# An attention layer's queries and keys laid out by group, its values' bias once per bank, three mixing products ahead, and ramp and square on ScalarE

## The chip, the cores and the metric

The kernel runs on one core of a Trainium2 chip. The metric is the device time of one execution in microseconds (us). The engines of a core work side by side, each through its own list of instructions in order: PE (TensorE) multiplies matrices into eight PSUM banks, DVE (VectorE), ACT (ScalarE) and POOL (GpSimd) work element by element, and SP issues the DMA transfers. They wait for one another by semaphores.

## The reference

The program adds four blocks to a stream `x` of 16 sequences of 128 tokens of 128 features: a mixture of experts that feeds an attention layer, a quantised feed-forward layer, a retention layer behind a mixing matrix, and a second mixture that feeds an attention whose projections are themselves mixtures. The change touches the first attention and the preparation of the mixing matrix. In the attention the 16 sequences are the positions and the 128 tokens of each the items of the batch, so each item attends over 16 positions; they fill one chunk (CHUNK is 64), and the reference's term between chunks is zero. Cut to what matters:

```python
xn = (q - mu) / sqrt(var + EPS) * ln_g + ln_b
u = silu(xn @ Wu.T + bu)
v = silu(xn @ Wv.T + bv)
base = silu(xn @ Wb.T + bb)
quad_q, quad_k = rope(base * qqw + qqb), rope(base * qkw + qkb)
quad_qk = einsum('bgne,bgme->bgnm', quad_q, quad_k)
kernel = where(causal, square(relu(quad_qk / CHUNK + bias)), 0.0)
quadratic = einsum('bgnm,bgme->bgne', kernel, v)
out = (u * quadratic) @ Wo.T + bo + shortcut
...
w_bot = einsum('bg,got->bot', y, weight * mask)     # the mixing matrix of a later block
```

## The kernel before

The program is written out by hand, engine by engine, in the functions `tensor`, `scalar`, `vector`, `gpsimd` and `sync`; the order of the lines is the order on each engine. `q.wait_ge(name, n)` holds the engine until the signal `name` has been raised n times, `.then_inc(S(name), 1)` raises it. LANES says which signals share a semaphore.

The 2048 tokens are columns, features are partitions. Position l (0 to 15) of item s (0 to 127) is column 128 l + s. For the attention the columns are seen as 16 m + t: group t gathers the 8 items with s mod 16 = t at all 16 positions, 128 places m, and a mask keeps a product within its item and causal. Groups are taken in four chunks of four, so a chunk fills a bank of 4 x 128 columns.

- PE, L527 to L539: the values, eight banks of two groups. Each half of a bank is three products of 256 columns (weights and activations split in two float16 parts) and one product of 3 rows (`ON3`, `BV3`) that adds the bias.
- POOL, L1848, and DVE, L1426: the rotation. POOL writes `base * cos + ...` for queries into QQ and for keys into QK, DVE adds the swapped half times sine in place, 16 operations each of 128 columns, one for a position. The columns stay 128 l + s.
- PE, L546: keys times queries, one product for each group. Both operands are read through `qqv` and `qkv`, views in which a group's 128 columns lie 16 elements, 64 bytes, apart.
- DVE, L1435 and L1438, four chunks in turn: the product over 64 plus the masked bias (signal `kadd`), then ramp and square in one operation (signal `k`).
- PE, L567: values times that, two banks a chunk. DVE, L1444: times U, read and written 64 bytes apart (signal `g`). PE, L575: the projection, which waits for all eight of them, and DVE, L1448, the sum with the stream.
- Between these PE makes eight products of 256 columns for the mixing matrix (L552, function `wbot`), in banks 0 and 1 in turn, and ACT evicts each to WBOT (L970). ACT also makes float16 copies of weights for the feed-forward layer (L959, FW16) and, in `c2_hi` (L948, L950), scales and rounds eight pieces of the second mixture's weights.
- Much earlier, in the loop over the experts, DVE splits the bias into three float16 parts (L1276, L1279) and builds the operand of the bias product (L1285, L1288), in step 32 of that loop. Next to them stand the experts' own operations on DVE, L1357 and L1363, whose results PE takes at L443.

Of the kernel before, what the change touches and what calls it, by code (L numbers as in the profile page):

```python
# [58 lines left out]
    (("ret_a", 1), ("fw_hi", 3), ("wbot", 8), ("l16", 4), ("sig_gates", 1), ("sigmoid", 4), ("sig_top", 2), ("gated16", 3), ("z", 4), ("x5", 4), ("qv_out", 8)),  # L59
# [4 lines left out]
    (("gated", 48), ("weff", 4), ("sin", 32), ("fw_lo", 3), ("k", 4), ("g", 8), ("x1", 4), ("l_max", 4), ("l_lo", 4),  # L64
# [48 lines left out]
def program(nc, A, out):  # L113
    with ExitStack() as ctx:
# [35 lines left out]
        BV3 = sb("BV3", [3, 4, 256], BF16)  # L150
# [130 lines left out]
        qqv = QQ.rearrange("p (m t) -> p t m", t=16)  # L281
        qkv = QK.rearrange("p (m t) -> p t m", t=16)
        KT = BASE.rearrange("p (t n) -> p t n", t=16)
        PROJ = {"base": (512, "bb", BASE), "u0": (0, "bu0", U0), "u1": (128, "bu1", U1)}
# [96 lines left out]
        def tensor(e):  # L381
# [146 lines left out]
            for t2 in range(8):  # L528
                bk = t2 % 4
                if t2 == 5:  # L530
                    for i in range(3):
                        turn_ffn(i)
                q.wait_ge(*(("ret_a", 1) if t2 == 0 else ("xg", 4) if t2 == 1 else ("weff", 4) if t2 < 4 else ("v", t2 - 3)))
                for h in range(2):
                    o = BK[bk][:, 256 * h:256 * h + 256]
                    for n, (wp, xp) in enumerate(SPLIT):
                        e.matmul(o, xnv[xp][:, 2 * t2 + h, :], AW16[:, wp, 256:512], start=(n == 0), stop=False)
                    t = e.matmul(o, ON3[:, :], BV3[:, 3, :], start=False, stop=True)
                t.then_inc(S("vmm"), 1)  # L539

# [7 lines left out]
            def wbot(o):  # L548
                q.wait_ge("l1p", 1)
                q.wait_ge("prep", PREP["kr"])  # L550
                q.wait_ge(*(("wbot", o - 1) if o >= 2 else ("kadd", 4)))
                e.matmul(BK[o % 2][:, 0:256], L1W[:, 128 * o:128 * o + 128], KRF, start=True, stop=True).then_inc(S("wbotmm"), 1)  # L552

            for c in range(4):
                for o in ((), (), (0, 1, 2), (3, 4, 5))[c]:
                    wbot(o)
                for ch in range(2):
                    bk = 2 + 2 * (c % 2) + ch
                    q.wait_ge("k", c + 1)
                    q.wait_ge("v", 8)  # L560
                    if c < 2:
                        q.wait_ge("u1", 2)
# [6 lines left out]
            for o in (6, 7):  # L569
                wbot(o)  # L570
# [276 lines left out]
        def scalar(e):  # L847
# [104 lines left out]
            for t2 in range(8):  # L952
                q.wait_ge("vmm", t2 + 1)
                q.wait_ge("var", 4)
                e.activation(VT[:, 2 * t2:2 * t2 + 2, :], BK[t2 % 4][:, :].rearrange("p (t f) -> p t f", t=2), ACT.Silu, scale=1.0 / AS).then_inc(S("v"), 1)
            for i in range(3):
                q.wait_ge("fwt", i + 1)
                rows = BK[4 + i][:, 0:384].rearrange("p (k n) -> p k n", k=3)
                e.activation(FW16[:, 0, 3 * i:3 * i + 3, :], rows, ACT.Copy, scale=WS).then_inc(S("fw_hi"), 1)  # L959
            q.wait_ge("pk2", 16)  # L960
            for dst, src, scale in ((ATT16[0], ATT[:, 2, :], AWS), (WV16[0], pk2("Wv1"), WS)):
                q.wait_ge("ret_a", 1)
                e.activation(dst, src, ACT.Copy, scale=scale).then_inc(S("mix_hi"), 1)
            for b in range(12, 16):
                c2_hi(b)

            def wbot(o):
                q.wait_ge("wbotmm", o + 1)
                q.wait_ge("sin", 32)
                e.activation(WBOT[:, :].rearrange("p (b o j) -> p b o j", b=16, o=8)[:, :, o, :],  # L970
                             BK[o % 2][:, 0:256].rearrange("p (b j) -> p b j", b=16), ACT.Copy).then_inc(S("wbot"), 1)

            for o in range(8):
                wbot(o)
                if o % 2:
                    c2_hi(4 + o // 2)
# [152 lines left out]
        def vector(e):  # L1129
# [141 lines left out]
            def prep_bv():  # L1271
# [13 lines left out]
                ts(BV3[:, 3, :], BV3[:, 0, :], idt[0:3, 0:1], None, ALU.mult).then_inc(prep.next(), 1)  # L1285
                for i in (1, 2):
                    then(prep)
                    stt(BV3[:, 3, :], BV3[:, i, :], idt[0:3, i:i + 1], BV3[:, 3, :], ALU.mult, ALU.add).then_inc(prep.next(), 1)  # L1288
# [141 lines left out]
            for c in range(4):  # L1430
# [6 lines left out]
                q.wait_ge("kadd", c + 1)  # L1437
                stt(kt, kt, 0.0, kt, ALU.max, ALU.mult).then_inc(S("k"), 1)  # L1438
# [636 lines left out]
```

## Time and profile before

| | us |
|---|---|
| median of 3 timed runs | 491.59 |
| lowest and highest of them | 490.78, 491.62 |
| the profiled execution, its own time | 490.49 |
| its span, first to last instruction | 488.7 |
| PE busy | 438.8 |
| DVE busy | 410.8 |
| ACT busy | 244.6 |
| POOL busy | 62.7 |

A row of a timeline shows when an instruction, or a run of like instructions on one engine, starts and how long it lasts, and in brackets how long the engine had nothing to do before it and whose result ended that. A float32 product appears as two records. Records of PE overlap, so the pace of a run is read from the distance of starts.

### The profile page before, as it was taken

How to read it: one execution, taken by the hardware profiler on the slowest of the kernel's cores; microseconds unless marked ns; L12 is line 12 of the kernel's file. 1: busy time of each engine (PE TensorE's matmuls, PEld its weight loads, DVE VectorE, ACT ScalarE, POOL GpSimd, SP SyncE). 2: the span in 40 equal slices, each digit the busy share in tenths (PEclk: the TensorE clock that was granted, in tenths of full speed). 3: DMA queues.
4: the chain of work that ended last, by engine and by line, in shares of the span. 5: the costliest groups of instructions: out<-in, count | busy, mean ns of one | idle time of the engine just before them, and what ended most of it. 6: DMA issues, size and time to landing. Idle time of an engine off the chain costs nothing.

```text
span 488.7 us, 9719 instructions
## 1 busy us (share of the span) xinstructions
PE 438.8 (90%) x3791; PEld 304.3 (62%) x3791; DVE 410.8 (84%) x919; ACT 244.6 (50%) x446; POOL 62.7 (13%) x77
## 2 busy tenths in 40 slices
PE   8999999998899989401899899999999999999997
PEld 6447999987358754100279876667656666655676
DVE  6997889777797659999876689986998999989786
ACT  5976555473856629895655554336224222423110
POOL 0007000000590705500081000000000000000000
PEclk9999999999999999855999998999999999999999
DMA  8979997950560003403330016545863000000000
GB/s 271 352 303 392 386 382 301 372 240 23 150 173 1 1 0 129 130 0 129 130 98 1 1 43 221 170 178 180 280 237 97 7 12 7 5 7 7 6 7 28
DMA packets 24629, 66.71 MB, mean 137 GB/s; under 512 B 3108, under 2 KB 6567, under 8 KB 24455
## 3 DMA queue, kind: packets, MB, share of 16 engines
q1 hardware_dynamic: 24144, 65.98, 37.7%
q8 instruction: 30, 0.49, 0.4%
q10 hardware_dynamic: 438, 0.11, 0.1%
q14 instruction: 17, 0.13, 0.1%
HBM read 38.68 MB, written 1.18 MB: 82 GB/s over the span
## 4 chain that ended last, share of the span: by engine, by line
PE 25%; DVE 25%; issue 4%; ACT 1%; DVEq 0%
PE bk L758 8%; DVE XT L1741 6%; DVE X L1729 4%; PE bk L766 4%; DVE RA L1769 4%; PE bk L803 3%; PE bk L625 2%; DVE RA L1548 1%; DVE WK L1590 1%; PE bk L778 1%; PE bk L634 1%; PE bk L668 1%; PE bk L685 1%; DVE QS L1456 1%; PE bk L694 1%
## 5 line engine op out<-in xcount | busy, mean ns | idle before, releaser
L758 PE MATMUL bk<-X,RB 128*128 128x512 f16 x384 | 94.6, 383 | 0.6 <-DVE X L1729 0.4
L1061 ACT ACTIVATE X<-RA 128x512 f16<-128x512 f32 x64 | 40.3, 630 | 100.9 <-DVE RA L1769 84.7
L1741 DVE SCALAR_TENSOR_TENSOR XT<-bk,WK,XT 128x128 f32<-128x128 f32 x192 | 67.0, 349 | 5.4 <-issue 0.2
L758 PEld LDWEIGHTS bk<-X,RB 128*128 128x128 f16 x384 | 37.0, 98 | 42.3 <-DVE X L1729 1.6
L766 PEld LDWEIGHTS bk<-RB,X 128*128 128x128 f16 x768 | 48.4, 98 | 15.4 <-issue 0.6
L766 PE MATMUL bk<-RB,X 128*128 128x128 f16 x768 | 53.5, 220 | 0.0
L1729 DVE TENSOR_TENSOR X<-RA,X 128x512 f16<-128x512 f32 x64 | 43.9, 685 | 1.1 <-ACT X L1061 1.1
L899 ACT ACTIVATE WK<-bk 128x512 f32<-128x512 f32 x48 | 28.6, 595 | 27.5 <-PE bk L414 21.9
L803 PE MATMUL bk<-RB,RA 128*128 128x512 f16 x144 | 38.8, 379 | 0.9 <-DVE RA L1786 0.9
L1357 DVE SCALAR_TENSOR_TENSOR RB<-WK,WCOL,bk 128x512 f32<-128x512 f32 x32 | 23.7, 744 | 10.0 <-ACT WK L899 10.0
L414 PE MATMUL bk<-X,RC 128*128 128x128 f16 x480 | 29.7, 219 | 0.0
L1363 DVE TENSOR_TENSOR RB<-RB 128x512 f16<-128x512 f32 x36 | 25.7, 715 | 3.9 <-ACT RB L909 3.6
L414 PEld LDWEIGHTS bk<-X,RC 128*128 128x128 f16 x480 | 27.9, 98 | 0.9
L909 ACT ACTIVATE RB<-RB 128x512 f16<-128x512 f32 x36 | 22.4, 623 | 5.2 <-DVE RB L1357 5.0
L409 PE MATMUL bk<-X,STG 128*128 128x512 f16 x96 | 22.9, 379 | 0.5 <-DVE X L1171 0.4
L1456 DVE TENSOR_REDUCE QS<-RA 128x1 f32<-128x512 f32 (+2 forms) x28 | 22.4, 836 | 0.1
L588 PE MATMUL bk<-PK1T,QS 128*128 128x128 f32 x5 | 1.9, 384 | 20.5 <-DVE QS L1459 20.5
L1848 POOL TENSOR_SCALAR RA<-RA,ROPE 128x128 f32<-128x128 f32 x16 | 9.4, 586 | 81.4 <-ACT RA L929 81.4
L409 PEld LDWEIGHTS bk<-X,STG 128*128 128x128 f16 x96 | 9.2, 97 | 16.1 <-issue 5.2
L443 PE MATMUL bk<-RB,RC 128*128 128x128 f16 x240 | 16.6, 219 | 2.0 <-DVE RB L1363 2.0
L803 PEld LDWEIGHTS bk<-RB,RA 128*128 128x128 f16 x144 | 12.6, 98 | 7.3 <-DVE RA L1786 1.3
L1867 POOL TENSOR_TENSOR RB<-X,RB 128x1024 f16<-128x1024 f32 x8 | 17.1, 2132 | 0.7
(345 smaller groups left out, 887.3 us busy)
## 6 DMA issues: line engine op xcount, KB each, us to landing
RC<-RA SPq DMA_DIRECT2D x20, 768.0 KB, 5.2
STG<-RA SPq DMA_DIRECT2D x8, 768.0 KB, 5.3
RC<-expert_weights SPq DMA_DIRECT2D x22, 256.0 KB, 6.2
RC<-in_wx SPq DMA_DIRECT2D x7, 768.0 KB, 8.2
X<-in_w SPq DMA_DIRECT2D x8, 512.0 KB, 3.5
RA<-RA SPq DMA_DIRECT2D x4, 768.0 KB, 5.0
STG<-expert_weights SPq DMA_DIRECT2D x12, 256.0 KB, 6.5
QT<-expert_weights SPq DMA_DIRECT2D x8, 256.0 KB, 4.6
```

The source lines that it names most:

```text
L409: t = e.matmul(bank[:, :], W16[:, o:o + 128], X16[:, xp, cc(a)], start=(n == 0), stop=(n == 2))
L414: t = e.matmul(bank[:, bb_(jj)], w[:, o:o + 128], X16[:, xp, bb_(a)], start=(n == 0), stop=(n == 2))
L758: t = e.matmul(BK[m][:, :], P16[:, wp, wo:wo + 128], ZH[:, n % 4, xp, :], start=(e1 == 0 and i == 0), stop=(e1 == 15 and i == 2))
L766: t = e.matmul(BK[2][:, bb_(b)], ZH[:, n % 4, xp, bb_(b)], P16[:, wp, wo:wo + 128], start=(e1 == 0 and b == 0 and i == 0), stop=(e1 == 15 ...
L803: t = e.matmul(bank_o(n)[:, :], OT16[:, xp, bb_(4 * c + b)], P16[:, wp, 6144 + 512 * g:6656 + 512 * g], start=(i == 0), stop=(i == 2))
L899: e.activation(ge[u % 3], pair(k)[0][:, :], ACT.Gelu_apprx_tanh, scale=1.0 / WS).then_inc(S("gelu"), 1)
L1061: e.activation(ZH[:, r, 0, :], zf[r], ACT.Copy).then_inc(S("z_hi"), 1)
L1357: stt(hf[u % 3], ge[u % 3], w, pair(k)[1][:, :], ALU.mult, ALU.mult).then_inc(S("gated"), 1)
L1363: tt(H16[:, u % 3, 1, :], hf[u % 3], H16[:, u % 3, 0, :], ALU.subtract).then_inc(S("h_lo"), 1)
L1456: return red(dst, src, X_AX, ALU.max, apply_absolute_value=True)
L1729: tt(ZH[:, n % 4, 1, :], zf[n % 4], ZH[:, n % 4, 0, :], ALU.subtract).then_inc(S("zlo"), 1)
L1741: stt(XT[:, bb_(t_)], bank_o(n)[:, bb_(i)], RW[:, t_, e1:e1 + 1], XT[:, bb_(t_)], ALU.mult, ALU.add).then_inc(S("acc"), 1)
```

## The change

- The rotated queries and keys go to new places, QQG and QKG, in which a group's 128 columns lie in one piece. The addition of the sine part on DVE reads as before and writes its 128 results into 8 places of each of 16 groups: from one result to the next the group changes, 128 elements (512 bytes) further. PE's views of them are in one piece.
- The bias of the values is added by one product of 3 rows and 512 columns, ahead of the six others of a bank. Its operand, BVD, holds the bias twice, so the three DVE operations that build it write 512 columns.
- Three of the eight mixing products stand right behind the values on PE, ahead of keys times queries, in banks 7, 2 and 3; two ahead of the third chunk's products with V, two ahead of the fourth's, one behind. Product 5 waits until product 3 is evicted, 6 for 4, 7 for 5.
- Ramp and square leave DVE and are two ACT operations in place. In LANES the signals `k` and `wbot` get semaphores of their own.

In the order of PE, from the values' last bias product to the projection, before (RA and WK are keys, queries and V; RB alone is a mixing product):

```order
L538 MATMUL bk<-BV,ON 128x256
L546 MATMUL bk<-RA,X 128x128 x16
L567 MATMUL bk<-RA,WK 128x128 x16
L552 MATMUL bk<-RB 128x256 x3
L567 MATMUL bk<-RA,WK 128x128 x8
L552 MATMUL bk<-RB 128x256 x3
L567 MATMUL bk<-RA,WK 128x128 x8
L552 MATMUL bk<-RB 128x256 x2
L575 MATMUL bk<-RA,PK0T 128x512 x8
```

and now, from the values' last bank on:

```order
L538 MATMUL bk<-BVD,ON 128x512
L542 MATMUL bk<-AW,WBOT 128x256 x6
L549 MATMUL bk<-RB 128x256 x3
L559 MATMUL bk<-RA,RB 128x128 x16
L574 MATMUL bk<-RA,WK 128x128 x16
L549 MATMUL bk<-RB 128x256 x2
L574 MATMUL bk<-RA,WK 128x128 x8
L549 MATMUL bk<-RB 128x256 x2
L574 MATMUL bk<-RA,WK 128x128 x8
L549 MATMUL bk<-RB 128x256
L581 MATMUL bk<-RA,PK0T 128x512 x8
```

Three mixing products moved from behind the second chunk to the front; products 3 and 4 took their place, and 5 and 6 stand ahead of the fourth chunk.

On ACT, from FW16 (FW) to the first evictions of mixing products (WBOT), before; RC is a piece of weights, scaled and then rounded:

```order
L959 ACTIVATE FW<-bk 128x384 x3
L963 ACTIVATE AW<-ATT 128x128
L963 ACTIVATE AW<-PK2T 128x128
L948 ACTIVATE RC<-RC 128x512
L950 ACTIVATE RC<-RC 128x512
...
L970 ACTIVATE WBOT<-bk 128x16x16 x2
L948 ACTIVATE QT<-QT 128x512
```

and now, from the first three evictions to the fourth and fifth (L981 is the ramp, L983 the square; each pair of them and of L954, L956 stands four times):

```order
L965 ACTIVATE WBOT<-bk 128x16x16 x3
L973 ACTIVATE FW<-bk 128x384 x3
L977 ACTIVATE AW<-ATT 128x128
L977 ACTIVATE AW<-PK2T 128x128
L981 ACTIVATE RA<-RA 128x512
L983 ACTIVATE RA<-RA 128x512
...
L954 ACTIVATE RC<-RC 128x512
L956 ACTIVATE RC<-RC 128x512
...
L965 ACTIVATE WBOT<-bk 128x16x16 x2
L954 ACTIVATE QT<-QT 128x512
```

Three evictions moved ahead of FW16, and the four ramps and squares stand between FW16 and the four scalings, which the fourth eviction is still behind.

The diff, cut to what the text speaks of:

```diff
-        BV3 = sb("BV3", [3, 4, 256], BF16)
+        BV3 = sb("BV3", [3, 3, 256], BF16)
+        BVD = sb("BVD", [3, 2, 256], BF16)
...
-        qqv = QQ.rearrange("p (m t) -> p t m", t=16)
-        qkv = QK.rearrange("p (m t) -> p t m", t=16)
+
+        QQG, QKG = big(0), RB[:, 0:2048]
+        qqv, qkv = (x.rearrange("p (t m) -> p t m", t=16) for x in (QQG, QKG))
+        qqn, qkn = (x.rearrange("p (t m) -> p m t", t=16) for x in (QQG, QKG))
         KT = BASE.rearrange("p (t n) -> p t n", t=16)
+        BK_M = [BK[i] for i in (7, 2, 3, 1, 0, 1, 0, 1)]
...
+                e.matmul(BK[bk][:, :], ON3[:, :], BVD[:, :, :].rearrange("p a n -> p (a n)"), start=True, stop=False, skip_group_check=True)
                 for h in range(2):
                     o = BK[bk][:, 256 * h:256 * h + 256]
                     for n, (wp, xp) in enumerate(SPLIT):
-                        e.matmul(o, xnv[xp][:, 2 * t2 + h, :], AW16[:, wp, 256:512], start=(n == 0), stop=False)
-                    t = e.matmul(o, ON3[:, :], BV3[:, 3, :], start=False, stop=True)
+                        t = e.matmul(o, xnv[xp][:, 2 * t2 + h, :], AW16[:, wp, 256:512], start=False, stop=(h == 1 and n == 2), skip_group_check=True)
                 t.then_inc(S("vmm"), 1)
+
+            def wbot(o):
+                q.wait_ge("l1p", 1)
+                q.wait_ge("prep", PREP["kr"])
+                q.wait_ge(*(("u1", 4), ("v", 7), ("v", 8), ("kadd", 4), ("kadd", 4), ("wbot", 4), ("wbot", 5), ("wbot", 6))[o])
+                e.matmul(BK_M[o][:, 0:256], L1W[:, 128 * o:128 * o + 128], KRF, start=True, stop=True).then_inc(S("wbotmm"), 1)
+
+            for o in range(3):
+                wbot(o)
...
             for c in range(4):
-                for o in ((), (), (0, 1, 2), (3, 4, 5))[c]:
+                for o in ((), (), (3, 4), (5, 6))[c]:
                     wbot(o)
...
+            for o in range(3):
+                wbot(o)
             for i in range(3):
                 q.wait_ge("fwt", i + 1)
...
+            for c in range(4):
+                kt = KT[:, 4 * c:4 * c + 4, :]
+                q.wait_ge("kadd", c + 1)
+                e.activation(kt, kt, ACT.Relu).then_inc(S("ramp"), 1)
+                q.wait_ge("ramp", c + 1)
+                e.activation(kt, kt, ACT.Square).then_inc(S("k"), 1)
             for b in range(12, 16):
                 c2_hi(b)
...
-            for o in range(8):
+            for o in range(3, 8):
                 wbot(o)
-                if o % 2:
-                    c2_hi(4 + o // 2)
+                if o > 3:
+                    c2_hi(o)
...
-                ts(BV3[:, 3, :], BV3[:, 0, :], idt[0:3, 0:1], None, ALU.mult).then_inc(prep.next(), 1)
+                twice = [BV3[:, i, :].unsqueeze(1).to_broadcast([3, 2, 256]) for i in range(3)]
+                ts(BVD[:, :, :], twice[0], idt[0:3, 0:1], None, ALU.mult).then_inc(prep.next(), 1)
                 for i in (1, 2):
                     then(prep)
-                    stt(BV3[:, 3, :], BV3[:, i, :], idt[0:3, i:i + 1], BV3[:, 3, :], ALU.mult, ALU.add).then_inc(prep.next(), 1)
+                    stt(BVD[:, :, :], twice[i], idt[0:3, i:i + 1], BVD[:, :, :], ALU.mult, ALU.add).then_inc(prep.next(), 1)
...
-                for i, (o, dst) in enumerate(((0, QQ), (4, QK))):
+                for i, (o, src, dst) in enumerate(((0, QQ, qqn), (4, QK, qkn))):
                     for l in range(4 * c, 4 * c + 4):
                         q.wait_ge("cos", 2 * l + i + 1)
-                        stt(dst[:, bb_(l)], BSW[:, bb_(l)], ROPE[:, o + 1, l:l + 1], dst[:, bb_(l)], ALU.mult, ALU.add).then_inc(S("sin"), 1)
+                        a, b = (x[:, bb_(l)].rearrange("p (m t) -> p m t", t=16) for x in (BSW, src))
+                        stt(dst[:, 8 * l:8 * l + 8, :], a, ROPE[:, o + 1, l:l + 1], b, ALU.mult, ALU.add).then_inc(S("sin"), 1)
...
-                q.wait_ge("kadd", c + 1)
-                stt(kt, kt, 0.0, kt, ALU.max, ALU.mult).then_inc(S("k"), 1)
```

## Rows read from the trace of the kernel before

**Rows 1.** of the page: span, and busy tenths of PE in 40 slices
```profile
span 488.7 us, 9719 instructions
PE   8999999998899989401899899999999999999997
```

**Rows 2.** busy times, 150 to 157 us: us, PE, PEld, DVE, ACT, POOL (instructions), PEclk, DMA, GB/s
```profile
150.00:157.00 7.00, 7.00 (x33) 6.76 (x32) 5.13 (x9) 6.43 (x14) 0.00 (x0) 1.00 0.01 2
```

**Rows 3.** timeline of PE: start us, us, engine line op out<-in xcount [idle before <-releaser]
```profile
138.30 0.52 PE L537 MATMUL bk<-AW,WBOT 128*128 128x256 f16 x3 [0.82 <-ACT ATT L945]
138.75 0.28 PE L538 MATMUL bk<-BV,ON 3*128 3x256 bf16 x1
138.96 0.55 PE L537 MATMUL bk<-AW,WBOT 128*128 128x256 f16 x3
150.33 7.29 PE L546 MATMUL bk<-RA,X 128*128 128x128 f32 x32
157.45 3.75 PE L567 MATMUL bk<-RA,WK 128*128 128x128 f32 x32
161.04 1.77 PE L552 MATMUL bk<-RB 128*128 128x256 f32 x6
169.19 7.13 PE L575 MATMUL bk<-RA,PK0T 128*128 128x512 f32 x16 [0.34 <-DVE RA L1444]
237.98 8.12 PE L625 MATMUL bk<-RA,FW 128*128 128x512 f16 x36 [1.33 <-DVE RA L1563]
```

**Rows 4.** DVE: source views of L1426, L1444 (ns min/median/max, first, last start), then the timeline
```profile
L1426 DVE SCALAR_TENSOR_TENSOR RA<-RA,ROPE x16: 342/346/375, 140.0 to 147.5; 128x128 f32<-128x128 f32 x16
L1444 DVE TENSOR_TENSOR RA<-RA,bk x8: 1032/1070/1093, 159.0 to 168.1; 128x512 f32<-128x512 f32 x8
147.78 1.13 DVE L1426 SCALAR_TENSOR_TENSOR X<-RA,ROPE,X 128x128 f32<-128x128 f32 x4
151.45 1.49 DVE L1419 SCALAR_TENSOR_TENSOR FW<-bk,FW 128x384 f16<-128x384 f32 x3 [2.54 <-ACT FW L959]
153.57 0.69 DVE L1438 SCALAR_TENSOR_TENSOR RA<-RA 128x512 f32<-128x512 f32 x1
158.39 0.69 DVE L1438 SCALAR_TENSOR_TENSOR RA<-RA 128x512 f32<-128x512 f32 x1
167.13 2.01 DVE L1444 TENSOR_TENSOR RA<-RA,bk 128x512 f32<-128x512 f32 x2 [1.38 <-PE bk L567]
```

**Rows 5.** timeline of ACT around the scalings
```profile
150.93 1.25 ACT L959 ACTIVATE FW<-bk 128x384 f16<-128x384 f32 x3
152.44 0.65 ACT L948 ACTIVATE RC<-RC 128x512 f32<-128x512 f32 x1
153.12 0.63 ACT L950 ACTIVATE RC<-RC 128x512 f16<-128x512 f32 x1
153.66 0.61 ACT L948 ACTIVATE RC<-RC 128x512 f32<-128x512 f32 x1
161.67 0.82 ACT L970 ACTIVATE WBOT<-bk 128x256 f32<-128x256 f32 x2 [4.36 <-PE bk L552]
```

**Rows 6.** timeline of DVE, 76 to 80 us, in the experts' stage
```profile
76.78 0.41 DVE L1279 TENSOR_TENSOR BV<-BV 3x256 f32<-3x256 f32 x1
77.44 0.21 DVE L1281 TENSOR_SCALAR ON<-ONES 3x128 bf16<-3x128 f32 x1
77.68 0.27 DVE L1285 TENSOR_SCALAR BV<-BV,PK1T 3x256 bf16<-3x256 bf16 x1
77.99 0.98 DVE L1288 SCALAR_TENSOR_TENSOR BV<-BV,PK1T 3x256 bf16<-3x256 bf16 x2
78.90 0.73 DVE L1357 SCALAR_TENSOR_TENSOR RB<-WK,WCOL,bk 128x512 f32<-128x512 f32 x1
79.56 0.67 DVE L1363 TENSOR_TENSOR RB<-RB 128x512 f16<-128x512 f32 x1
```

**Rows 7.** timeline of PE beside it
```profile
80.29 0.84 PE L443 MATMUL bk<-RB,RC 128*128 128x128 f16 x12 [0.55 <-DVE RB L1363]
```

More of the change, by code:

```diff
@@ L58 @@
     (("gelu", 48), ("u0", 4), ("v", 8), ("lora", 4), ("ff", 24), ("up16", 3), ("o16", 12), ("x3", 4), ("su", 16), ("z_hi", 64)),
-    (("ret_a", 1), ("fw_hi", 3), ("wbot", 8), ("l16", 4), ("sig_gates", 1), ("sigmoid", 4), ("sig_top", 2), ("gated16", 3), ("z", 4), ("x5", 4), ("qv_out", 8)),
+    (("ret_a", 1), ("fw_hi", 3), ("l16", 4), ("sig_gates", 1), ("sigmoid", 4), ("sig_top", 2), ("gated16", 3), ("z", 4), ("x5", 4), ("qv_out", 8)),
     (("aw_hi", 1), ("xn_hi", 4), ("sig16", 5), ("vv", 4), ("sqr", 4), ("exp", 16)),
@@ L62 @@
     (("x_hi", 4), ("wt16", 1), ("wts0", 1), ("wts", 3), ("ot_hi", 3)),
-    (("gated", 48), ("weff", 4), ("sin", 32), ("fw_lo", 3), ("k", 4), ("g", 8), ("x1", 4), ("l_max", 4), ("l_lo", 4),
+    (("gated", 48), ("weff", 4), ("sin", 32), ("fw_lo", 3), ("g", 8), ("x1", 4), ("l_max", 4), ("l_lo", 4),
      ("ff_max", 24), ("gate16", 4), ("gated_ff", 5), ("ot_ff", 4), ("o_lo", 12), ("x2", 4), ("pp", 4), ("w2", 2), ("weighed", 64), ("zw", 16)),
@@ L547, in tensor @@
                 t.then_inc(S("kmm"), 1)
[L548 to L552, printed above, removed]
             for c in range(4):
-                for o in ((), (), (0, 1, 2), (3, 4, 5))[c]:
+                for o in ((), (), (3, 4), (5, 6))[c]:
                     wbot(o)
@@ L561, in tensor @@
                     if c < 2:
-                        q.wait_ge("u1", 2)
+                        q.wait_ge("wbot", 3)
                         q.wait_ge("fw_lo", 3)
@@ L568, in tensor @@
                     t.then_inc(S("gmm"), 1)
-            for o in (6, 7):
-                wbot(o)
+            wbot(7)
             for c in range(4):
@@ L955, in scalar, with wbot @@
                 e.activation(VT[:, 2 * t2:2 * t2 + 2, :], BK[t2 % 4][:, :].rearrange("p (t f) -> p t f", t=2), ACT.Silu, scale=1.0 / AS).then_inc(S("v"), 1)
+            def wbot(o):
+                q.wait_ge("wbotmm", o + 1)
+                q.wait_ge("vmm", 8)
+                e.activation(WBOT[:, :].rearrange("p (b o j) -> p b o j", b=16, o=8)[:, :, o, :],
+                             BK_M[o][:, 0:256].rearrange("p (b j) -> p b j", b=16), ACT.Copy).then_inc(S("wbot"), 1)
+            for o in range(3):
+                wbot(o)
             for i in range(3):
@@ L963, in scalar @@
                 e.activation(dst, src, ACT.Copy, scale=scale).then_inc(S("mix_hi"), 1)
+            for c in range(4):
[4 more added lines that the diff above has]
+                e.activation(kt, kt, ACT.Square).then_inc(S("k"), 1)
             for b in range(12, 16):
                 c2_hi(b)
[L967 to L971, printed above, removed]
-            for o in range(8):
+            for o in range(3, 8):
                 wbot(o)
-                if o % 2:
-                    c2_hi(4 + o // 2)
+                if o > 3:
+                    c2_hi(o)
             for c in range(4):
```

## The prediction, made before the changed kernel ran

> **What bounds the kernel now.** I read the page first, for the span and the 40 slices [rows 1]. The attention layer lies at 118 to 190 us, and its middle, which the change rewrites, at 138 to 170. Page part 4, the chain, does not reach back so far, so the rest comes from the timelines of PE, DVE and ACT in that stretch, read side by side. The reader is to see that in 150 to 157 us PE is busy without a gap [rows 2], and that PE's rows from 150.33 to 169.19 follow one another with no idle time in front until the last [rows 3]. PE is the bound there, and the longest block is the 16 products of keys and queries (L546, 32 records, two for each float32 product): 157.45 - 150.33 = 7.12 us. The same form, 128x128 float32, takes 161.04 - 157.45 = 3.59 us at L567 [rows 3]. The difference is how the operands lie: at L546 both are read with 64 bytes between neighbours, at L567 in one piece. DVE rotates (L1426, 16 operations on queries and 16 like them on keys) from 140.0 until 147.78 + 1.13 = 148.91, then waits 2.54 us for ACT's first FW16 [rows 4]. ACT does four of its eight scalings (L948, L950) and waits 4.36 us for PE [rows 5]. The stretch ends where the output projection (L575) begins, at 169.19, behind DVE's last product with U [rows 3, 4]; from there one engine hands to the next, and I take what is gained at 169.19 to last to the end.
>
> **The bias, prepared twice as wide.** Three DVE operations at 77.68 to 78.97 go from 256 to 512 columns [rows 6]. A two-operand DVE operation takes 0.41 us for 256 columns and 0.67 for 512 [rows 6], so 0.26 each for the two at L1288. The one at L1285 takes 0.27 against 0.21 for 128 columns at L1281, some 0.1 more. Together 0.6 us (bounds 0.3, if the second half streams at L1285's rate, and 0.8). Far ahead of attention, but not free: right behind them stand L1357 and L1363, and PE waits at 80.29, idle 0.55 us, for just this L1363 [rows 6, 7]. After it PE is full to about 115 us [rows 1]. So +0.6 us is handed on to everything later.
>
> **The bias product once per bank.** A half bank takes 138.96 - 138.30 = 0.66 to 0.69 us [rows 3]. Its three products of 256 columns are worth 0.11 each (36 products of 512 columns in 8.12 us, 0.226 each [rows 3]), so the 3-row bias with the pauses around it costs 0.36. Eight of 16 go, and the eight left are 0.11 longer: 8 x (0.36 - 0.11) = 2.0 us. PE ends this part at 150.33 + 0.6 - 2.0 = 148.9. In front of the key products come three mixing products, 1.6 us for three [rows 3] and the third behind the last Silu; PE is free at 150.5.
>
> **The rotation, written by group.** These 32 operations are the same, but each result now lands 512 bytes from its neighbour. Nothing in the trace writes so; the nearest row is L1444, which reads and writes U with 64 bytes between neighbours: 1.03 to 1.09 us for 512 columns against 0.69 for L1438 [rows 4], 0.34 more, 0.085 for 128 columns. Bounds: nothing, if the strided write hides behind the 0.35 us that one operation takes now, and 0.117, if the time of its columns doubles as PE's pace does between L567 and L546 [rows 3]: 0.69 us for 512 columns and 0.34 for 128 make 0.35/384 = 0.91 ns a column, 0.117 us for 128. I take 0.085, from the only strided DVE row: 32 x 0.085 = 2.7 us. The rotation then ends at 148.91 + 0.6 + 2.7 = 152.2, later than PE is free (150.5), and the key products start there, 1.9 us later than before. What the bias product saved becomes idle time on PE.
> The Trainium skill's page "Vector Engine (DVE) Microarchitecture Reference", section 5.2, gives 1.05 ns a column for streams in one piece and 1.71 for a destination that hops 4 KiB at each element; by that the sum stays, since 128 x 0.66 ns is the 0.085 of the row.
>
> **From there to the projection.** Step by step, with durations of the rows. DVE's three FW16 remainders take 1.49 us [rows 4] and still stand ahead of the first sum: 152.1 to 153.6. Their input is there: ACT ends the last Silu at 149.9, three evictions of 0.41 at 151.1, FW16 (1.25) at 152.2 [rows 5]. The key products run beside that at L567's pace, 0.9 us a chunk. Two are done at 154.0, the other two need the bank of the sums, 154.2 and 154.9. PE ends them at 156.0; before it was 157.45.
>
> The sums (0.69) come at 154.2, 154.9, 156.0, 156.9. Ramp and square leave DVE, four times 0.69 [rows 4], and become two passes on ACT. The nearest pair is L948 and L950, 0.65 and 0.63 us, the next pair 1.22 us later [rows 5] and 1.18 in the later ones. So chunks are ready at 155.5, 156.7, 157.9 and 159.05. Before, the last was ready at 158.39 + 0.69 = 159.08 [rows 4]: three and a half microseconds less on PE, and the last chunk is no earlier. PE does two chunks with V at 156.0 to 159.6, mixing products 3 and 4 to 160.4, third chunk to 162.2 (1.79 each).
>
> Then the new wait. Product 5 writes the bank of product 3, which ACT has to evict, and on ACT the eviction of 3 stands behind the squares and behind four pairs of scalings: 159.0 + 4 x 1.18 = 163.7. Queued behind product 5 on PE are product 6, the fourth chunk and the projection. In the kernel before these pairs ran at 152.44 to 157.3, while ACT had nothing else [rows 5]. Evictions end at 164.1 and 164.4, PE has idled 1.9 us, product 5 and 6 run to 165.1 and the fourth chunk's last record ends at 167.0. DVE's last two products take 2.01 us and end 1.15 us behind PE's last record [rows 4]: 168.2. The projection starts there: 169.19 - 168.2 = 1.0 us earlier.
>
> The profiled execution took 490.49 us around a span of 488.7 [rows 1]; less 1.0 it is 489.5. The median of the three timed runs is 491.59, 1.1 above it, so a median of timed runs comes to 490.6, the time I predict.
>
> A rule speaks against one edit: "ScalarE: Activation LUTs", Rules for kernel authors, in the Trainium skill tells to do relu, max and mul on VectorE, not ScalarE. The row agrees in that one 0.69 us DVE operation is replaced by 1.28 us on ACT. Had it stayed on DVE, the last square would come at 158.9, the scalings would be over by 157.5 and PE would not idle for ACT; DVE would then end its products at 166.7, 2.4 us ahead of before instead of 1.0.
>
> **Rivals.**
> 1. One of the two DVE prices falls away. If the strided write costs nothing, the start is set by ACT's FW16 instead (first remainder at 151.4), 0.7 us earlier: 489.9. If PE regains the 0.6 us before attention: 490.0. For it: PE had idle time at about 118 us. Against it: that idle time is itself a wait for DVE.
> 2. Slower, by the strided write alone. It sits ahead of everything, so each 0.01 us on one of the 32 costs 0.32. The gain is gone at 0.085 + 1.0/32 = 0.115 us, and it is a loss of over 0.2% from 0.146. At twice what the U products show, 0.17 to 0.19, the rotation ends 2.7 to 3.4 us later still: 493.3 to 494.0, say 493.8. For it: 512 bytes is not 64, and only a write is moved. Against it: L1444 pays for two strided streams, here there is one. The same page of the Trainium skill has 2.50 ns a column for a destination stepping by 24 words, which would be this rival; no run here shows such a step.
> 3. The change does not do what it says: key products keep 0.22 us a record because they are the first float32 block, not because of the stride. Then they end at 159.3, the last square comes 2.5 us later and all behind it: 493.1. Against it stands L567, whose operands differ in nothing but layout.
>
> **How the numbers follow.** A measurement of this kernel tells 0.2%, 1.0 us, from no change. Forecast: 0.55, own range 489.9 to 491.3; half of that is over 1.0 us faster, half within. Rival 1: 0.22, nearly all faster. Rival 2: 0.13. Rival 3: 0.04. The rest, 0.06, is mixed. Faster 0.275 + 0.20 = 0.47; slower 0.17; no change 0.36. The range goes from 489.2 (both prices gone is 489.3) to 492.4, part of the way into rivals 2 and 3.
>
> **What would show it.** Right: PE's bias rows eight, of 512 columns, and its part 2.0 us shorter; L546's successor at 0.11 us a record; rotation at 0.43 us (now 0.35) a piece; PE idle about 2 us ahead of the fifth chunk's mixing product with ACT as releaser; the projection at 168.2. Wrong: rotation at 0.35 or over 0.5; no idle time behind L1288's wider successors at 80 us beyond the 0.55; or a projection that starts earlier than 167.5, which would mean that ACT's scalings did not hold PE up.

## The result, and the profile after

The changed kernel takes 488.72 us (median of 5 runs, 488.39 to 489.81); the kernel before, timed beside it, 491.21 (490.35 to 491.62). The ratio is 0.9958, with an interval of 0.9941 to 0.9975: faster by 2.5 us, 0.5%. Forecast were 490.6 us and a gain of 1.0, with a range from 489.2: the direction held, the size did not. The profiled execution took 488.41 us around a span of 486.5 (before: 490.49 and 488.7).

The page's span and PE's 40 slices, and then the busy times of 150 to 157 us, as in [rows 1, 2]:

```profile
span 486.5 us, 9707 instructions
PE   8999999998899889302799999999999999999997
```

```profile
150.00:157.00 7.00, 5.81 (x52) 5.62 (x51) 5.05 (x8) 5.82 (x13) 0.00 (x0) 1.00 0.00 1
```

The slices look alike. In the stretch PE was busy without a gap before; now it works 5.81 of 7.00 us and gets 52 instructions done instead of 33. PE is no longer the bound there. The timeline of PE after, which answers to [rows 3]:

```profile
138.63 0.37 PE L538 MATMUL bk<-BVD,ON 3*128 3x512 bf16 x1 [0.82 <-ACT ATT L951]
...
148.51 1.55 PE L549 MATMUL bk<-RB 128*128 128x256 f32 x6
149.89 1.95 PE L559 MATMUL bk<-RA,RB 128*128 128x128 f32 x16
153.03 2.05 PE L559 MATMUL bk<-RA,RB 128*128 128x128 f32 x16 [1.19 <-DVE RA L1451]
154.92 3.74 PE L574 MATMUL bk<-RA,WK 128*128 128x128 f32 x32
158.49 1.03 PE L549 MATMUL bk<-RB 128*128 128x256 f32 x4
159.36 1.95 PE L574 MATMUL bk<-RA,WK 128*128 128x128 f32 x16
162.91 1.13 PE L549 MATMUL bk<-RB 128*128 128x256 f32 x4 [1.60 <-ACT WBOT L965]
...
167.03 5.42 PE L581 MATMUL bk<-RA,PK0T 128*128 128x512 f32 x12 [0.78 <-DVE RA L1458]
```

The values' part lasts 148.51 - 138.63 = 9.88 us (before 150.33 - 138.30 = 12.03). The key products (L559) run at the pace of L574, half in one go and half after the sums have freed their banks. PE idles 1.60 us ahead of mixing product 5. The projection starts at 167.03 instead of 169.19: 2.16 us earlier, and the span is 2.2 shorter, so what is gained there does last to the end. (Of the 2.16, 0.22 is a head start of this execution, see the end of this section; 1.94 is the change's.) DVE and ACT after, answering to [rows 4, 5]: two rows of source views (ns min/median/max, first and last start), the timeline of DVE, that of ACT:

```profile
L1442 DVE SCALAR_TENSOR_TENSOR RA<-RA,ROPE x16: 406/436/466, 140.4 to 147.9; 128x128 f32<-128x128 f32 x16
L1458 DVE TENSOR_TENSOR RA<-RA,bk x8: 1028/1078/1136, 156.0 to 165.9; 128x512 f32<-128x512 f32 x8
```

```profile
148.15 1.20 DVE L1442 SCALAR_TENSOR_TENSOR RB<-RA,ROPE,X 128x128 f32<-128x128 f32 x4
150.89 1.49 DVE L1434 SCALAR_TENSOR_TENSOR FW<-bk,FW 128x384 f16<-128x384 f32 x3 [1.55 <-ACT FW L973]
...
164.97 2.01 DVE L1458 TENSOR_TENSOR RA<-RA,bk 128x512 f32<-128x512 f32 x2 [2.49 <-PE bk L574]
```

```profile
149.20 1.28 ACT L965 ACTIVATE WBOT<-bk 128x256 f32<-128x256 f32 x3
150.38 1.25 ACT L973 ACTIVATE FW<-bk 128x384 f16<-128x384 f32 x3
...
157.76 0.61 ACT L954 ACTIVATE RC<-RC 128x512 f32<-128x512 f32 x1
...
162.49 0.64 ACT L965 ACTIVATE WBOT<-bk 128x256 f32<-128x256 f32 x2
```

One rotation operation lasts 0.436 us now (0.346 before), and yet the 32 are over at 148.15 + 1.20 = 149.35, 9.0 us behind their first (140.35), where before they took 8.9 (140.03 to 148.91). Then DVE waits 1.55 us for ACT's first FW16. On ACT that stands behind the last Silu and three evictions; behind the squares come the four pairs of scalings, and behind these the eviction that PE waits for. Upstream, DVE and PE after, answering to [rows 6, 7]:

```profile
77.46 0.34 DVE L1300 TENSOR_SCALAR BVD<-BV,PK1T 3x512 bf16<-3x512 bf16 x1
77.84 1.51 DVE L1303 SCALAR_TENSOR_TENSOR BVD<-BV,PK1T,BVD 3x512 bf16<-3x512 bf16 x2
```

```profile
80.67 0.84 PE L447 MATMUL bk<-RB,RC 128*128 128x128 f16 x12 [1.15 <-DVE RB L1378]
```

PE's idle time there is 1.15 us instead of 0.55. This execution was 0.22 us ahead until then (80.67 - 80.29 = 0.38, less the 0.60), which is why attention begins only 0.33 later.

### The profile page after: what moved, and what is told of

It reads as the page before. It is cut to its first block, busy times and chain, and to the rows that moved or that the text cites. A ratio compares the mean times of both kernels' runs of the same rounds, so it can differ in the third digit from the quotient of the medians.

```text
span 486.5 us, 9707 instructions
## 1 busy us (share of the span) xinstructions
PE 433.6 (89%) x3783; PEld 301.2 (62%) x3783; DVE 408.8 (84%) x915; ACT 249.1 (51%) x454; POOL 63.4 (13%) x77
## 3 DMA queue, kind: packets, MB, share of 16 engines
HBM read 38.68 MB, written 1.18 MB: 82 GB/s over the span
## 4 chain that ended last, share of the span: by engine, by line
PE 25%; DVE 25%; issue 4%; ACT 1%; DVEq 0%
PE bk L764 8%; DVE XT L1755 6%; DVE X L1743 4%; PE bk L772 4%; DVE RA L1783 4%; PE bk L809 3%; PE bk L631 2%; DVE RA L1562 1%; DVE WK L1604 1%; PE bk L784 1%; PE bk L640 1%; PE bk L674 1%; PE bk L691 1%; DVE QS L1470 1%; PE bk L700 1%
## 5 line engine op out<-in xcount | busy, mean ns | idle before, releaser
L447 PEld LDWEIGHTS bk<-RB,RC 128*128 128x128 f16 x240 | 14.2, 98 | 4.7 <-DVE RB L1378 2.9
```

What stands on the lines that cost most here:

```text
L447: t = e.matmul(bank[:, bb_(a % 4)], w[:, o:o + 128], H16[:, u % 3, xp, bb_(jj)], start=(j == 0 and jj == 0 and n == 0), stop=(j == 1 and j ...
```

## The experiments

Two questions stood after the result. Why did a write with 512 bytes between neighbours, which makes one operation 0.09 us longer, cost the row of 32 nothing? And what sets the time now, part by part? Starts are compared within one execution where executions differ upstream, by the first mixing product (L549, 148.51 in the changed kernel).

**1. The U products split.** The even half reads with 64 bytes between neighbours, the odd half writes so.

```
-  tt(uv, uv, BK[...], ALU.mult)
+  flat = (QKG, QQG)[ch][:, cc(c)].rearrange("p (t m) -> p t m", t=4)
+  to, of = ((flat, uv), (uv, flat))[ch]
+  tt(to, of, BK[...], ALU.mult)
```

> Reads the price of a strided stream on DVE at 512 columns, read apart from write. The U products of the even half read U with 64 bytes between neighbours and write in one piece elsewhere; those of the odd half read in one piece elsewhere and write U with 64 bytes between neighbours (so the products with U are not the reference's). Now each does both and takes 1.00 to 1.05 us, against 0.69 in one piece. Theory R (a strided read is what costs, a strided write is free): even about 1.03, odd 0.69. Theory W (the forecast: the write costs): even 0.69, odd 1.03. Theory H (each costs at 512 columns, and in the rotation's 128-column operations it hides under a fixed part): both between, about 0.86 or both 1.03. The time of the whole is of no interest.

Measured, in the timeline of DVE (even, odd, even, odd):

```profile
156.23 1.05 DVE L1460 TENSOR_TENSOR RB<-RA,bk 128x512 f32<-128x512 f32 x1 [0.20 <-PE bk L574]
157.20 1.05 DVE L1460 TENSOR_TENSOR RA<-RA,bk 128x512 f32<-128x512 f32 x1
158.08 1.03 DVE L1460 TENSOR_TENSOR RB<-RA,bk 128x512 f32<-128x512 f32 x1
159.02 1.05 DVE L1460 TENSOR_TENSOR RA<-RA,bk 128x512 f32<-128x512 f32 x1
```

A strided stream on either side makes the operation nearly as long as on both (1.03 to 1.05 against 1.08), so theories R and W fall as they stood. The distance of the starts differs: 0.97 and 0.94 behind one that reads strided, 0.88 behind one that writes strided. That second number is no slower than PE delivers (0.89, experiment 3), so here the write is not seen to hold up the next operation; how much faster than 0.88 it could go is not shown.

**2. The rotation with strided reads.** GpSimd writes its half by group, so DVE reads one of its two operands at 512 bytes; queries are also written so, keys in one piece.

```
+  a = BSW[:, bb_(l)].rearrange("p (m t) -> p m t", t=16)
+  b = (qqn, qkn)[i][:, 8 * l:8 * l + 8, :]
+  to = b if i == 0 else QK[:, bb_(l)].rearrange("p (m t) -> p m t", t=16)
```

> The rotation's 32 operations in two kinds: the GpSimd engine writes its half of the rotation by group, so that DVE's 16 on queries read and write with 512 bytes between neighbours, and its 16 on keys read with 512 bytes and write in one piece (the key products then read the keys at 64 bytes, as the kernel before did). Now all 32 read in one piece, write strided, and take 0.32 us. Theory R: the strided read costs 0.085 each, so 0.41 for both kinds. Theory W: 0.41 for queries and 0.32 for keys. Theory H (short operations hide it): 0.32 to 0.33 for both. A second size theory, S (64 bytes cost, 512 don't): also 0.32 for both, told from H only by the U products.

The 0.32 us in the text above is a quarter of a row of four (1.29 us); a single operation of the changed kernel lasts 0.436. The timeline of DVE, queries and keys in turn, at a time when GpSimd is done:

```profile
150.47 1.54 DVE L1444 SCALAR_TENSOR_TENSOR RA<-RA,ROPE 128x128 f32<-128x128 f32 x4
151.91 1.48 DVE L1444 SCALAR_TENSOR_TENSOR X<-RA,ROPE,RB 128x128 f32<-128x128 f32 x4
153.30 1.49 DVE L1434 SCALAR_TENSOR_TENSOR FW<-bk,FW 128x384 f16<-128x384 f32 x3
```

Four operations take 1.44 and 1.39 us from start to start, whether they write strided or in one piece: 0.36 and 0.35 each, where the changed kernel has 0.26 (148.15 to 149.35, four of them, the last 0.41 long). The strided read costs 0.10, and the strided write nothing to speak of. Theory H, that short operations hide both, falls for the read. The strided write shows in the duration of one (0.436 - 0.346 = 0.090) and not in the distance. The Trainium skill's "Vector Engine (DVE) Microarchitecture Reference", section 5.2, gives 1.05 ns a column in one piece and 1.73 or 1.71 with a source or a destination that hops 4 KiB at every element: worked out for 128 columns, an estimate of 0.087 and 0.084. The trace agrees for the read's distance (0.10) and the write's duration (0.09); the distance behind a write, 0.26 as without, differs.

The same run (its span is 491.4 us) shows two things more. The busy times of PE in two stretches, its row of key products, and that of their weight loads (PEld) from 157.3 on:

```profile
153.80:157.20 3.40, 3.40 (x17) 0.53 0.01 2
157.60:160.40 2.80, 2.80 (x15) 1.00 0.00 0
```

```profile
153.45 7.24 PE L559 MATMUL bk<-RA,X 128*128 128x128 f32 x32 [3.04 <-DVE X L1444]
157.34 3.15 PEld L559 LDWEIGHTS bk<-RA,X 128*128 128x128 f32 x14
```

Here the queries lie in one piece and only the keys, which are the operand that PE loads as weights, lie 64 bytes apart. At a granted clock of 1.00, from 157.6 on, a record still takes 0.22 us, as with both strided: the keys alone are enough for the slow pace, and their loads last 0.31 us where the changed kernel's last 0.19. What strided queries alone would cost was not run. And PE, kept waiting 3.04 us by the late rotation, was granted 0.53 of its clock from 153.8 to 157.2, though it was at work again from 153.45; a record took 0.22 us at that clock too.

**3. The two strides swapped.** The rotation writes at 64 bytes, the U products work in one piece.

```
+  stt(dst.rearrange("p (m t) -> p t m", t=16)[:, l, :], BSW[:, bb_(l)], ..., src[:, bb_(l)], ...)
...
+  a, b = (x[:, 512 * c:512 * c + 512].rearrange("p (t m) -> p t m", t=4) for x in ((QKG, QQG)[ch], U[ch]))
+  tt(a, b, BK[...], ALU.mult)
```

> The two strides swapped: the rotation's 32 results of 128 columns land 64 bytes apart instead of 512 (in another order than the key products expect), and the eight U products of 512 columns read and write in one piece elsewhere (so the output is not the reference's). The runs before this one showed that a strided write makes one rotation operation 0.08 us longer, 0.43 for 0.35, and does not delay the next, whose start stays 0.26 to 0.31 us behind, while a strided read spaces the starts by 0.36 to 0.44. Theory H (a strided write's extra time is a tail beside which the next operation begins, up to about 0.1 us; with 512 columns the tail is four times longer and shows): the starts of the rotation stay at 0.26 to 0.31 here too, and the U products in one piece start 0.60 apart, as L1451's, for 0.97 to 1.00 strided. Rival S (only the 64-byte step costs): the rotation's starts go to 0.36 or more. Rival V (the U products are slow for another reason than their strides): they keep 0.95 to 1.0. The time of the whole is of no interest.

The timeline of DVE:

```profile
148.38 1.21 DVE L1441 SCALAR_TENSOR_TENSOR RB<-RA,ROPE,X 128x128 f32<-128x128 f32 x4
...
156.27 0.69 DVE L1458 TENSOR_TENSOR RB<-RA,bk 128x512 f32<-128x512 f32 x1 [0.20 <-PE bk L574]
157.16 0.69 DVE L1458 TENSOR_TENSOR RA<-RA,bk 128x512 f32<-128x512 f32 x1 [0.20 <-PE bk L574]
```

The rotation keeps its pace at 64 bytes too: 1.21 for four, as at 512. Rival S falls. The U products last 0.69 in one piece, so rival V falls; but their starts are 0.89 apart instead of the 0.60 expected, since they now wait for PE each time. That leaves one half of theory H open: whether with 512 columns the longer tail of a strided write would hold the next operation up can't be read from these runs, as PE's pace covers it.

**4. The forecast's case, made real.** All 32 operations read and write strided, so the rotation really is later.

```
+  b = (qqn, qkn)[i][:, 8 * l:8 * l + 8, :]
+  stt(b, a, ROPE[:, o + 1, l:l + 1], b, ALU.mult, ALU.add)
```

> All 32 rotation operations read and write with 512 bytes between neighbours; the rest is the changed kernel. Theory R: 32 x 0.085 = 2.7 us, the rotation ends at about 152.1 instead of 149.4, DVE's FW16 remainders start there instead of at 150.9, and the whole is 1.2 us longer: 489.9. That is also the case the forecast was made for, so the projection should then start at about 168.2. Theories H and S: no change, 488.7, unless the GpSimd engine gets slower by its strided write (0.59 us each now; DVE has to wait from about 0.66 on).

The ratio to before is 1.0039 (1.0009 to 1.0068), median 492.1, span 491.2: slower than the kernel before, and 2.2 us over theory R's 489.9. DVE's FW16 remainders start at 153.07 (expected 152.1: GpSimd's strided writes take 0.93 where they took 0.58, and with both engines at work DVE's starts are 0.41 apart), but the projection comes at 171.15. PE's timeline, and its busy times in two stretches (us, PE busy, PEclk, DMA, GB/s):

```profile
153.23 6.51 PE L559 MATMUL bk<-RA,RB 128*128 128x128 f32 x32 [3.15 <-DVE RB L1443]
```

```profile
150.00:152.00 2.00, 0.07 (x1) 1.00 0.00 0
152.00:158.00 6.00, 4.77 (x22) 0.50 0.00 1
```

PE sat idle for 3.15 us, the granted clock fell to 0.50, the lower of its two levels (1.2 GHz), and the key products took 0.213 us from start to start instead of 0.111: most of what the new layout brings was lost again at that clock.

**5. The gap filled.** The same kernel; PE repeats mixing product 2 six times in the gap, and ACT makes FW16 ahead of its evictions.

```
+  for _ in range(6 if o == 2 else 0):
+      e.matmul(BK_M[o][:, 0:256], L1W[...], KRF, start=True, stop=True)
```

> The kernel with strided reads and writes in the rotation once more, in which PE was idle for 3.15 us ahead of the key products, the granted clock fell to 0.50 from 152.0 to 158.5 us, and a key product took 0.213 us instead of 0.111. Now PE multiplies mixing product 2 six times more in that gap (the same result again), and ACT makes FW16 ahead of its evictions, so that the extra products delay nothing that DVE waits for. Theory C (idle time took the clock): the clock stays at 1.00, a key product takes 0.11 us, the last pair ends at 157.1, the projection starts at 169.2 instead of 171.15: 2.0 us less than that kernel's 492.1, so 490.1. Rival (the key products are slow because of where their operands lie or what else runs): 0.21 us a record as there, 171.1, 492.1.

PE's timeline and its busy times:

```profile
149.36 2.84 PE L550 MATMUL bk<-RB 128*128 128x256 f32 x12
...
153.39 4.05 PE L561 MATMUL bk<-RA,RB 128*128 128x128 f32 x32 [0.75 <-DVE RB L1445]
169.38 4.13 PE L583 MATMUL bk<-RA,PK0T 128*128 128x512 f32 x9 [0.78 <-DVE RA L1461]
```

```profile
152.00:158.00 6.00, 5.25 (x42) 1.00 0.00 1
```

With useless work in the gap the clock stays at 1.00, all 32 records take 4.05 us instead of 6.51, and the projection starts at 169.38 instead of 171.15; the span is 489.2 instead of 491.2. Theory C holds in the trace. From DVE's first FW16 remainder to the projection it is now 169.38 - 153.23 = 16.15 us, where experiment 4 took 171.15 - 153.07 = 18.08: the forecast's chain (16.1) behind a late rotation, and 1.9 us more with the lower clock. The timed median fell less, to 491.66 (ratio 1.0015, 0.9989 to 1.0042), and its interval and that of experiment 4 overlap, so by time alone the two are not told apart (the profiled execution of experiment 4 was 1.0 us above its median, this one 0.6 below). The Trainium skill's "TensorE: Matmul & The Clock Gate", Part 1, tells that the array's clock is halved when it idles; the trace agrees, with 0.50 behind 3.15 us of idle time in experiment 4 and 1.00 behind 1.19 and 1.60 in the changed kernel.

**6. The old layout alone.** `qqv, qkv` and the rotation's destination as before, all else as changed.

> Queries and keys back in the old order (rotation written in one piece, key products reading both operands at 64 bytes), all else as changed. The start of the key products hardly moves (149.9), since ACT's FW16 and not the rotation sets DVE's first sum; the products take 0.22 us a record instead of 0.11 and end at about 157.0, DVE's last sum at 157.9 instead of 156.0, ACT's last square at 159.3 instead of 157.85, so 1.45 us longer: 490.2. Rival: the gain comes from the layout almost whole (2.4 us, back to 491.1), because later waits stack up behind it. Rival: nothing, 488.7, if ACT's scalings set the end anyway.

The timeline of PE:

```profile
149.77 7.09 PE L559 MATMUL bk<-RA,X 128*128 128x128 f32 x32
...
168.10 4.13 PE L581 MATMUL bk<-RA,PK0T 128*128 128x512 f32 x9 [0.77 <-DVE RA L1457]
```

Median 490.30, ratio 1.0003 (0.9977 to 1.0028), span 487.7: 1.2 us over the changed kernel's. From the first mixing product (148.38) to the projection it takes 19.72 us instead of 18.52, so 1.20 longer; expected were 490.2 and 1.45. The first rival's 2.4 us falls by this trace; the timed ratio, whose interval is 2.5 us wide, does not tell the two apart, and speaks only against the second rival, 488.7.

**7. The bias product per half bank.**

```
-  e.matmul(BK[bk][:, :], ON3[:, :], BVD[...], start=True, stop=False, ...)
+      t = e.matmul(o, ON3[:, :], BVD[:, 0, :], start=False, stop=True)
```

> Bias prepared 256 columns wide and multiplied in once per half bank, as in the kernel before; all else as changed. Upstream DVE gets 0.6 us back (PE's idle time at about 80 us 0.55 instead of 1.15), and the values' part on PE is 2.0 us longer. My theory now: what the bias product saves is not lost as idle time on PE, since the last Silu, and behind it ACT's FW16, which sets DVE's first sum, comes 2.0 us earlier by it. So without it: -0.6 + 2.0 = 1.4 us later, DVE's FW16 remainders at 152.3 instead of 150.89, projection at 168.4, 490.1. Rival (the forecast's): PE's saving is hidden behind the rotation, only the 0.6 remains: 488.1.

The timelines of PE and of DVE:

```profile
80.29 0.84 PE L447 MATMUL bk<-RB,RC 128*128 128x128 f16 x12 [0.55 <-DVE RB L1377]
...
168.91 4.56 PE L581 MATMUL bk<-RA,PK0T 128*128 128x512 f32 x10 [0.80 <-DVE RA L1457]
```

```profile
152.74 1.49 DVE L1433 SCALAR_TENSOR_TENSOR FW<-bk,FW 128x384 f16<-128x384 f32 x3 [3.73 <-ACT FW L973]
```

Median 490.53, ratio 0.9995 (0.9978 to 1.0013): without this one edit no gain is left that stands clear of the noise. FW16 and the projection come 1.85 and 1.88 us later, and DVE waits 3.73 for ACT. The values' part lasts 150.35 - 138.30 = 12.05 us instead of 9.88, and from the mixing products to the projection it is 18.56 us, as in the changed kernel (18.52). The forecast's sentence that the saving "becomes idle time on PE" is refuted: through the last Silu and FW16 it reaches the end.

**8. The bias prepared narrow, read twice.** One product per bank, `BVD[:, 0, :].unsqueeze(1).to_broadcast([3, 2, 256])`, and the three operations 256 columns wide.

> Bias prepared 256 columns wide, as before, but still multiplied in once per bank, by reading the 256 columns twice; all else as changed. If the wider preparation costs 0.6 us at 80 us and nothing gives that back, PE's idle time there is 0.55 instead of 1.15, the values' part starts 0.6 earlier, and the whole is 488.1. Rival: a later wait takes it back: 488.7. Rival: the operand read twice slows the bias product (now 0.31 us from its start to the next): more than 488.7.

Median 487.86, ratio 0.9949 (0.9912 to 0.9987). PE's idle time at 80 us is 0.55 again, the values' first product starts at 137.83 (0.80 earlier, of which this execution was 0.26 ahead from the start), the bias products keep their 0.31 us to the next, and the span is 485.7. In the trace the 0.6 us was handed on, as forecast; by the timed runs alone, whose interval takes in the changed kernel's 0.9958, it is not told from no change.

**9. FW16 first on ACT**, ahead of the three evictions.

> ACT makes the three FW16 ahead of its three evictions instead of behind them; all else as changed. If DVE's first sum is set by ACT's FW16 and not by the rotation any more, DVE's remainders start at 149.7 instead of 150.89, the pair of key products that waits for the sums starts 1.1 us earlier without PE's idle 1.19, the last square is at 156.7, the scalings and with them product 5 come 1.1 us earlier: 487.6, span 485.4. Rival W (the forecast's: the rotation's writes set it): nothing, 488.7. If a write cost even 0.035 us each, the rotation would end 1.1 us later and nothing would be gained.

The timelines of DVE and of PE:

```profile
150.23 1.49 DVE L1434 SCALAR_TENSOR_TENSOR FW<-bk,FW 128x384 f16<-128x384 f32 x3 [0.37 <-ACT FW L971]
```

```profile
149.01 1.55 PE L549 MATMUL bk<-RB 128*128 128x256 f32 x6
150.40 4.01 PE L559 MATMUL bk<-RA,RB 128*128 128x128 f32 x32
166.41 5.85 PE L581 MATMUL bk<-RA,PK0T 128*128 128x512 f32 x13 [0.81 <-DVE RA L1458]
```

This execution is 0.50 late at L549 (149.01). Against it FW's remainders start 1.16 us earlier than in the changed kernel, PE runs all 32 key products without a gap, and the projection comes 1.12 earlier. Median 487.92, ratio 0.9916 (0.9885 to 0.9947). So ACT's queue, not the rotation, sets DVE's start.

**10. Ramp and square back on DVE; 11. evictions 3 to 6 ahead of the scalings.**

```
+  stt(kt, kt, 0.0, kt, ALU.max, ALU.mult).then_inc(S("k"), 1)      (10, and the two activations away)
...
+  for o in range(3, 7):
+      wbot(o)
+  for b in (12, 13, 14, 15, 4, 5):
+      c2_hi(b)                                                      (11)
```

> Ramp and square back on DVE, one operation a chunk as before; all else as changed. My theory: ACT then scales from 152.0 on, four pairs by 156.7, evicts product 3 as soon as PE has made it, and PE's 1.60 us of idle time ahead of product 5 goes; the projection starts at 165.4 instead of 167.03 and the whole is 1.6 us shorter: 487.1, span 484.9. Rival: DVE becomes the bound with four operations of 0.69 more, the second pair of key products starts later, and the gain is under 0.5 us. Rival: the projection is earlier and a later stage takes it back (488.7).

> Ramp and square stay on ACT, but the evictions of mixing products 3 to 6 stand ahead of the scalings in its queue. If it is the queue order and not the squares' engine that holds PE up, PE's 1.60 us of idle time ahead of product 5 goes here as well: projection at 165.4, 1.6 us shorter, 487.1, span 484.9. Rival: the scalings, which now end some 4 us later (172 instead of 168.7), are missed by the next stage, and nothing is gained or time is lost.

The projection, of 10 and then of 11:

```profile
165.39 7.13 PE L581 MATMUL bk<-RA,PK0T 128*128 128x512 f32 x16 [0.78 <-DVE RA L1454]
```

```profile
164.88 5.42 PE L581 MATMUL bk<-RA,PK0T 128*128 128x512 f32 x12 [0.76 <-DVE RA L1458]
```

In both product 5 follows the third chunk without idle time (161.37 and 160.88): the 1.60 us are gone. From the first mixing product (148.30 and 148.24) to the projection it takes 17.09 and 16.64 us, where the changed kernel takes 18.52: 1.4 and 1.9 less. Medians 487.46 (ratio 0.9910, 0.9876 to 0.9945) and 487.86 (0.9938, 0.9907 to 0.9970). So the wait is the queue's order, and it goes with the squares left on ACT as well as without them. The profiled execution of experiment 11 has a span of 489.5, with a granted clock of 0.83 at 280 to 320 us where the changed kernel has 0.96; only its part up to the projection is read.

**12. Three edits together**, those of 8, 9 and 11.

> Three edits of earlier runs together: evictions 3 to 6 ahead of the scalings, FW16 ahead of evictions 0 to 2, bias prepared 256 columns wide and read twice. Alone they moved the start of the projection, against the start of the mixing products of the same execution, by -1.9 and -1.1 us, and the third is expected to give 0.6 upstream. If they add up the projection starts 3.0 us sooner behind the mixing products and the whole is 3.6 us shorter: 485.1. Rival: they share a wait, since the evictions come 1.1 us earlier but PE's products as well; then 2.5 us in all, 486.2.

The timeline of PE:

```profile
147.87 1.55 PE L549 MATMUL bk<-RB 128*128 128x256 f32 x6
...
163.36 7.54 PE L581 MATMUL bk<-RA,PK0T 128*128 128x512 f32 x16 [0.77 <-DVE RA L1457]
```

From the first mixing product to the projection 15.49 us, 3.03 less than 18.52: inside attention they add up as expected. Median 485.80 (485.22 to 486.64), ratio to before 0.9891 (0.9861 to 0.9922), the fastest of all the versions. The span, 484.1, is 2.4 us under the changed kernel's though the projection starts 3.67 earlier; 1.3 us are given back behind attention. The traces show where: 0.4 between the start of the projection and the next products (7.38 us from L581 to L589 instead of 6.97), 0.5 between L621 and L640 (11.27 us instead of 10.75), where PE's granted clock is 0.50 over L621's products and 1.00 in the changed kernel, and the rest in smaller pieces. Why is not tested.

## Why the prediction missed, step by step

- **The failed step: the rotation, "32 x 0.085 = 2.7 us".** The duration was nearly right: one operation went from 0.346 to 0.436 us, and the forecast said 0.43. The multiplication was wrong. The records of operations on DVE overlap: [rows 4] shows four in 1.13 us while one takes 0.346, and 4 x 0.346 is 1.38. What 32 of them cost is the distance of their starts, and this stayed at 0.26 to 0.31 us; only the last one's tail counts, and it ends 1.5 us before DVE has anything else to do. The forecast's own lower bound, "nothing", had the right size, though not by a write that hides within the operation: the operation does get longer. "Rotation at 0.43 a piece" came true as a sign and said nothing on the cost; the sign to ask for was the start of the next instruction.
- **The start of the sums.** With 2.7 taken off, ACT's FW16 sets it, which is rival 1's mechanism at another size: 150.89 measured, 151.4 in the rival, 152.1 in the forecast. Rival 1 came out too late since the values' part fell by 2.15 us, not 2.0, and attention began 0.33 later, not 0.6; 0.22 of that is the head start of this execution, which is luck.
- **"What the bias product saved becomes idle time on PE"** followed from the failed step, and fell with it: in experiment 7 the saving (12.05 - 9.88 = 2.17 us) is whole at the projection.
- **From the sums to the projection the chain held.** Forecast from 152.1 to 168.2, 16.1 us; measured from 150.89 to 167.03, 16.14. Key products at L574's pace, two passes on ACT of 1.18 a chunk, the wait of product 5 (1.9 forecast, 1.60 measured), its releaser, and two last U products ahead of the projection all stand in the rows. That scalings and not the squares' engine hold PE up is shown by experiments 10 and 11. So one of the forecast's signs of being wrong misled: a projection earlier than 167.5 was to mean that ACT's scalings did not hold PE up; it came at 167.03, and they did, for 1.60 us. The start of the chain was early, not the wait gone. What ramp and square on DVE would have given, 2.4 - 1.0 = 1.4 us in the forecast's sum, is what experiment 10 measured. The Trainium skill's rule to keep relu and mul off ScalarE ("ScalarE: Activation LUTs", Rules for kernel authors) agrees with experiment 10, whose projection comes 1.4 us earlier; experiment 11 gains more with them on ScalarE.
- **The bias preparation** cost the 0.6 us forecast, and handed it on (experiment 8, in the trace).
- **The clock** was in no rival. It is how a late rotation would have cost more than its own lateness: 1.9 us in experiment 4 against 5, so had the rotation come at 152.2 as forecast, the projection could have come later than 168.2 as well; that case was not run.
- **The last 0.8 us** of the distance from 490.6 to 488.72 is no mechanism. The forecast put the timed median 1.1 us over the profiled execution, from three runs; after the change it stood 488.72 - 488.41 = 0.3 over it.

The parts, by the span's change when each is undone: bias product and its preparation +1.9 us, layout +1.2, squares on ACT -1.0. They add up to 2.1 of the 2.2, but that is closer than such spans carry: each is one execution, and the five of the changed kernel lie between 486.5 and 487.9. By the start of the projection, head starts taken off, they are 2.17 - 0.60 = 1.6, 1.2 and -1.4, together 1.4 of 1.9. The 0.5 left over may belong to the three mixing products ahead of the key products, the one part of the change that no run undid alone, or to edits that help each other; which is not shown. Two edits bring most of the gain, and the squares on ACT pay some of it back through a queue's order.

## What to carry to other kernels

Price a run of like instructions by the distance of their starts, not by the duration of one times their count: where four take less time than four durations, a longer tail may cost nothing, and a longer front costs in full. When work moves to another engine, look at what stands in that engine's queue ahead of the results that others wait for; here the order of independent work was worth more than the engine. And a wait of some 3 us on TensorE can cost twice, once as a wait and once as a lower clock behind it (here 1.9 us more).

## What the runs showed of the hardware that was not expected

- A strided write on DVE lengthens an operation of 128 columns by 0.09 us and leaves the start of the next where it was, at 64 bytes as at 512; a strided read moves the next start by 0.10 us. At 512 columns either makes the operation 0.35 us longer (0.69 to 1.04), both together hardly more (1.08).
- GpSimd pays for a strided write as well: its 128-column operation went from 0.45 to 0.56 us alone, and from 0.58 to 0.93 beside DVE's rotation, which read strided in that run too (experiment 4). By the starts it is 0.43 to 0.45 alone and 0.57 to about 0.83 beside DVE.
- Behind an idle time of 3.15 us the granted clock was 0.50 for 6 us, though PE was busy again from 153.2 on, and behind one of 3.04 (experiment 2) it was 0.53 for 3.4 us; behind 1.19, 1.60 and, in experiment 5, 0.75 us it stayed at 1.00.
- Keys read as weights 64 bytes apart keep a 128x128 float32 record at 0.22 us by themselves, at a granted clock of 1.00 as at 0.53 (experiment 2); in one piece, both operands, it is 0.11 at 1.00 and 0.213 at 0.50 (experiment 4).
